# Attention with a routed mixture of experts: another order of work in the odd periods of attention, and on the load queue

## What was changed

TensorE and ScalarE: in odd periods both transposes (T1) come ahead of both value projections (V), and all of them ahead of the transpose of o (OT); before, the second transpose and the second value projection came behind OT. VectorE: in odd periods the selection moves behind `normalise`, the second `lo_of_x` moves ahead of the second normalisation (`norm2`), `lo_of_o` ahead of routing, and `gate` behind routing. ScalarE: the sums of the gate products of tile t - 1 at the end of period t become those of tile t - 2 behind the first copy of period t. SP: the early load of the first item's rows asks for 512 known rows instead of 256, the wait for all stored rows moves from ahead of the items to the padding and the loads that need it, and the padding stores of a long first expert move from behind the first item to behind the second one; the loads of w2 then come right behind the first item.

```diff
--- before.py
+++ after.py
@@ -311,13 +311,9 @@
                 jobs += [("QK", 4 * u + 1), ("QK", 4 * u + 2)]
             if not even and u < NP:
                 if u + 1 < NP:
-                    jobs.append(("T1", 2 * u + 2))
-                jobs.append(("V", 2 * u))
+                    jobs += [("T1", 2 * u + 2), ("T1", 2 * u + 3)]
+                jobs += [("V", 2 * u), ("V", 2 * u + 1)]
             jobs.append(("OT", t))
-            if not even and u < NP:
-                if u + 1 < NP:
-                    jobs.append(("T1", 2 * u + 3))
-                jobs.append(("V", 2 * u + 1))
             return jobs
 
         FIRST = ([("T1", 0), ("T1", 1)] + [("QK", j) for j in range(4)] + [("T1", 2), ("T1", 3), ("V", 0), ("V", 1)])
@@ -453,7 +449,7 @@
             n_early = sp.value_load(early[0:1, 0:1], min_val=0, max_val=T)
             sp.wait_ge(rows_sent, upto(NP - 2))
             sp.wait_ge(t1_done, upto(NT))
-            with sp.If(n_early >= IR):
+            with sp.If(n_early >= 2 * IR):
                 sp.dma_start(xr[:], rows_dram[0:IR, 0:XR].rearrange("(i p) c -> p i c", p=P)).then_inc(ld_rows, 16)
             sp.wait_ge(x2_ready, upto(NT))
             store_x2(slice(NT - TPC, NT))
@@ -485,9 +481,8 @@
                 sp.dma_start(item_g[:], rows_dram[bass.ds(row, IR), XR:XW].rearrange("(i p) c -> p i c", p=P)
                              ).then_inc(ld_item_g, 16)
 
-            sp.wait_ge(rows_sent, upto(NP))
-
             def write_padding():
+                sp.wait_ge(rows_sent, upto(NP))
                 for e in range(E):
 
                     for n in range(2 if e == E - 1 else 1):
@@ -496,13 +491,14 @@
                 sp.wait_ge(pads_out, 16 * (E + 1))
 
 
-            with sp.If(end[0] < 2 * IR):
+            with sp.If(end[0] < 3 * IR):
                 write_padding()
-            with sp.If(n_early < IR):
+            with sp.If(n_early < 2 * IR):
+                sp.wait_ge(rows_sent, upto(NP))
                 load_rows(row_of(0))
 
             def late_padding(first):
-                with sp.If(end[0] >= 2 * IR):
+                with sp.If(end[0] >= 3 * IR):
                     write_padding()
 
             def item(n):
@@ -510,13 +506,10 @@
                 wait_apart(sp, next_kept, upto(n + 1))
                 load_rows(row_of(n + 1))
                 wait_apart(sp, y_gate, upto(IT * n))
+                sp.wait_ge(rows_sent, upto(NP))
                 load_gates(row_of(n))
 
-            def after_first(first):
-                late_padding(first)
-                next_w2(0)
-
-            over_items(sp, counts, 0, item, after_first, lambda first: None, lambda first: next_w1(1))
+            over_items(sp, counts, 0, item, lambda first: next_w2(0), late_padding, lambda first: next_w1(1))
             over_items(sp, counts, 1, item, lambda first: next_w2(1), lambda first: None, lambda first: next_w1(2))
             over_items(sp, counts, 2, item, lambda first: next_w2(2))
             over_items(sp, counts, 3, item)
@@ -758,15 +751,20 @@
                     w1_hi(0)
                 if t == NT - 1:
                     w2_hi(0)
+                routed = select_period(chosen) == t
                 first, *others = [job for job in own_jobs(t) if job[0] in evict]
                 evict[first[0]](first[1])
-                if select_period(chosen) == t:
+                if t >= 2:
+                    sum_logits(t - 2)
+                for kind, n in others:
+                    if routed and (kind, n) in (("V", t + 1), ("OT", t)):
+                        weigh_choice(chosen)
+                        chosen, routed = chosen + 1, False
+                    evict[kind](n)
+                if routed:
                     weigh_choice(chosen)
                     chosen += 1
-                for kind, n in others:
-                    evict[kind](n)
-                if t > 0:
-                    sum_logits(t - 1)
+            sum_logits(NT - 2)
             sum_logits(NT - 1)
             while chosen < NP:
                 weigh_choice(chosen)
@@ -1039,27 +1037,28 @@
 
                 u, even = t // 2 + 1, t % 2 == 0
                 chosen = [w for w in range(NP) if select_period(w) == t]
-                for w in chosen:
-                    select(w)
                 if even and t + 1 < NT:
                     neg_max(t + 1)
                 if t > 0:
                     residual(t - 1)
                 normalise(t)
+                for w in chosen:
+                    select(w)
                 if not even and t + 1 < NT:
                     neg_max(t + 1)
                     if u + 1 < NP:
                         lo_of_x(2 * u + 2)
                 if t + 1 < NT:
                     add_max(t + 1)
+                if not even and u + 1 < NP:
+                    lo_of_x(2 * u + 3)
                 if t > 0:
                     norm2(t - 1)
-                    gate(t - 1)
+                lo_of_o(t)
                 for w in chosen:
                     route(w)
-                lo_of_o(t)
-                if not even and u + 1 < NP:
-                    lo_of_x(2 * u + 3)
+                if t > 0:
+                    gate(t - 1)
 
             dve.wait_ge(rstd1_ready, 1)
             norm1(2)
@@ -1349,16 +1348,14 @@
                         max_scores(t + 1)
                         if u + 1 < NP:
                             job("T1", 2 * u + 2)
+                            job("T1", 2 * u + 3)
                         job("V", 2 * u)
                         move_max(t + 1)
+                        job("V", 2 * u + 1)
                 job("OT", t)
                 for w in range(NP):
                     if select_period(w) == t:
                         count_places(w)
-                if not even and u < NP:
-                    if u + 1 < NP:
-                        job("T1", 2 * u + 3)
-                    job("V", 2 * u + 1)
 
             start_counts(pe, t1_done, qk_done, v_done, mx_done, mt_done, st_done, pv_done, ot_done, pj_done,
                          rt_done, t_done, s1_done, s2_done)
```

## The computation

```python
B, N, C = x.shape                     # 32, 64, 288; c is (32, 288)
mod = silu(c) @ w_adaln + b_adaln
sh_msa, sc_msa, g_msa, sh_mlp, sc_mlp, g_mlp = split(mod, 6)
h = ln(x) * (1 + sc_msa) + sh_msa
q, k, v = split_heads(h @ w_qkv + b_qkv)          # 16 heads
o = softmax(q @ k.T * hd ** -0.5) @ v
x = x + g_msa * (o @ w_proj + b_proj)
xf = (ln(x) * (1 + sc_mlp) + sh_mlp).reshape(-1, C)
gate_logits = xf @ w_gate
top2 logits -> gates = softmax(top2 logits), cw[t, e] = gate or 0
hmid = gelu(xf @ w1[e] + b1[e]); eo = hmid @ w2[e] + b2[e]
return x + g_mlp * sum_e(cw[t, e] * eo[t, e])
```

## Baseline

| | |
|---|---|
| median of 3 runs | 581.94 us (580.16 to 582.96) |
| profiled execution, its own time | 577.66 us |
| its span | 575.9 us |
| mean granted TensorE clock | 0.887 |
| TensorE matmul busy | 476.7 us (83%) |
| VectorE / ScalarE / GpSimd busy | 335.2 / 252.1 / 198.3 us (58 / 44 / 34%) |
| 100 to 250 us (attention): TensorE / VectorE / ScalarE / GpSimd busy | 125.2 / 103.7 / 70.2 / 66.6 us |
| 250 to 300 us (end of attention, first item): TensorE busy, granted clock | 28.2 us, 0.58 |
| 300 to 575 us (experts): TensorE busy, granted clock | 253.6 us, 0.96 |

### One profiled run, no edit

How to read it: one execution, slowest core, us unless ns; L and a number is a source line. 1 busy time by engine, 2 the same in 40 slices (tenths; PEclk the granted TensorE clock), 3 DMA queues, 4 the chain that set the end, 5 groups by cost and what they waited for, 6 DMA issues and landing times.

```text
span 575.9 us, 15444 instructions
## 1 busy us (share of the span) xinstructions
PE 476.7 (83%) x5568; PEld 447.8 (78%) x5568; DVE 335.2 (58%) x836; ACT 252.1 (44%) x576; POOL 198.3 (34%) x232
## 2 busy tenths in 40 slices
PE   0857979787979788873297998998999999999990
PEld 0137978787878787763196998997999999999990
DVE  5362476666757576877746555474674455544451
ACT  1014444444444444562265542774674444444440
POOL 6055033374544543034333232224333222223221
PEclk9958988798988889865589999997999999999996
DMA  8685103943523232354658152565222222232320
GB/s 285 219 185 115 45 2 102 298 111 112 126 95 84 94 83 96 84 202 162 213 189 317 37 178 84 169 198 173 73 61 77 72 83 87 85 87 79 87 73 7
DMA packets 36468, 71.00 MB, mean 123 GB/s; under 512 B 4203, under 2 KB 24813, under 8 KB 36410
## 3 DMA queue, kind: packets, MB, share of 16 engines
q1 hardware_dynamic: 28802, 47.94, 30.0%
q0 software_dynamic: 5872, 20.06, 9.6%
q10 hardware_dynamic: 1736, 2.23, 1.2%
HBM read 49.27 MB, written 21.68 MB: 123 GB/s over the span
## 4 chain that ended last, share of the span: by engine, by line
PE 63%; DVE 11%; issue 9%; DMA 6%; POOL 5%; SPq 2%; ACT 2%; DVEq 0%; POOLq 0%; ACTq 0%
PE ps L1418 20%; PE ps L1405 20%; PE ps L1180 12%; PE ps L1321 6%; POOL rows_scratch L599 2%; DMA w_ada_sb<-in_L_cond_b_adaln_dram 2%; PE ps L1205 2%; DVE y L961 1%; DMA rows_scratch<-pad_rows 1%; PE ps L1198 1%; DVE gated L970 1%; DVE y L959 1%; DMA xr<-rows_scratch 1%; PE ps L1284 1%; DMA rows_scratch<-y,places 1%
## 5 line engine op out<-in xcount | busy, mean ns | idle before, releaser
L1405 PE MATMUL ps<-xT,w1s 128*128 128x256 f32 (+1 forms) x1071 | 133.6, 287 | 9.6 <-issue 5.2
L1405 PEld LDWEIGHTS ps<-xT,w1s 128*128 128x128 f32 (+1 forms) x1071 | 131.8, 196 | 10.7 <-issue 5.9
L1418 PE MATMUL ps<-w2s,hs 128*128 128x288 f32 x918 | 127.5, 298 | 0.0
L1418 PEld LDWEIGHTS ps<-w2s,hs 128*128 128x128 f32 x918 | 123.3, 190 | 0.9 <-DVE hs L1131 0.6
L655 POOL DMA_INDIRECT out_dram<-y_out,item_to x34 | 40.0, 1175 | 167.1 <-DVE y_out L1150 152.6
L1131 DVE TENSOR_TENSOR hs<-h,hs 128x512 fp32r<-128x512 f32 (+1 forms) x85 | 52.5, 637 | 59.1 <-ACT hs L789 59.0
L1180 PE MATMUL ps<-h,wqk 128*128 128x256 f32 (+1 forms) x448 | 67.0, 307 | 16.7 <-DVE h L901 16.7
L1180 PEld LDWEIGHTS ps<-h,wqk 128*128 128x128 f32 (+1 forms) x448 | 62.0, 212 | 18.4 <-DVE ox L901 15.9
L788 ACT ACT_TABLE_LOAD x17 | 21.8, 1283 | 111.1 <-PE ps L1405 111.1
L599 POOL DMA_INDIRECT rows_scratch<-y,places x32 | 35.1, 1097 | 58.9 <-issue 58.9
L788 ACT ACTIVATE h<-ps 128x512 f32<-128x512 f32 (+1 forms) x85 | 47.6, 559 | 16.4 <-PE ps L1405 9.3
(11 more groups left out here) (178 smaller groups left out, 695.9 us busy)
## 6 DMA issues: line engine op xcount, KB each, us to landing
mods<-mods_scratch SPq DMA_DIRECT2D x16, 432.0 KB, 5.9
xr<-rows_scratch SPq DMA_DIRECT2D x18, 360.0 KB, 3.3
w_raw<-in_L_cond_w_dram SPq DMA_DIRECT2D x4, 1296.0 KB, 8.8
item_g<-rows_scratch SPq DMA_DIRECT2D x17, 288.0 KB, 4.3
mods<-mods_scratch SPq DMA_DIRECT2D x16, 288.0 KB, 6.2
w_raw<-in_L_cond_w_dram SPq DMA_DIRECT2D x4, 1152.0 KB
rows_scratch<-pad_rows SPq DMA_DIRECT2D x5, 648.0 KB, 6.9
x_sb<-in_x_dram SPq DMA_DIRECT2D x4, 576.0 KB, 15.2
```

Of the source, the lines that this page charges most:

```text
L1405: last = M(unit_slot(j), w1s[e % 2][rows, a, j, :], xT[rows, b, :], start=(k == 0), stop=(k == len(PAIRS) - 1))
L1418: last = M(ps[:, 4 + i, 0:C], hs[:, a, j, rows], w2s[e % 2][:, b, j, :], start=(j == 0 and k == 0), stop=(j == HJ - 1 and k == 2))
```

## On the chip

The kernel now needs 3.1% less time.

| | before | after |
|---|---|---|
| median | 581.12 us (580.16 to 582.96, 4 runs) | 560.71 us (558.64 to 565.89, 4 runs) |
| ratio | | 0.969, 95% interval 0.963 to 0.975 |
| profiled execution, its own time (span) | 577.66 us (575.9) | 561.27 us (559.5) |
| mean granted TensorE clock | 0.887 | 0.894 |
| VectorE / ScalarE / GpSimd busy | 335.2 / 252.1 / 198.3 us | 333.3 / 252.8 / 199.8 us |

The kernel is 3% faster. VectorE, ScalarE and GpSimd are as busy as before, to within 2 us, and TensorE matmuls take 5.5 us less (476.7 and 471.2), so most of what went is idle time. The two spans differ by 16.4 us and the medians by 20.4 us: the profiled execution of before lay 3.5 us under its median. In later runs the same kernel before took 571.1 to 587.3 us, and the ratios of the experiments compare only the faster executions of both kernels (medians of before: 575.1 and 577.3 us).

The account below looks back on a forecast made before the run. TensorE was taken as busiest in attention but idle at fixed places. Idle time of 22.8 us plus 3.5 on the load queue made 26.3; less 4 and 3, about 19, so 581.94 - 19 gives 563 us, range 552 to 575.

Parts of the forecast that it names:

- The gain is removed idle time, 22.8 us at most.: TensorE in attention: removing waits of 15.2, 4.4 and 3.2 us, with no work left out, gains 22.8 us at most.
- The wait for the split: Head of even periods: key and query products wait for VectorE's second split of h, 15.2 us in six waits.
- the one before the value products: Odd periods: 4.4 us of "issue" wait, read as a late exponential because ScalarE sums the gate products first.
- the one in period 14: Before period 14: the late exponential shows once as a wait of 3.2 us.
- I take off 4 us: Attention, an estimate: selection before odd-period row maxima and later routing make VectorE and GpSimd limits, costing 4 us.
- Another 3 us at the end of the stage: Period 15: selection waits for gate sums behind the last transpose copy, last projection and two routings follow; costs 3 us.
- On the load queue I count 3.5 us: SP queue: padding stores no longer precede the third item's rows, for which TensorE waited 3.58 us; gains 3.5 us.
- The way to slower that was named: GpSimd: late row stores delay normalisations and deviations, 15.2 us return as other waits; near 586 us, slower by over 0.5% 0.05.
- the 7 us of costs: The prediction's deductions: 4 us for selection and later routing in attention, 3 us at the end of the stage.

## Afterwards

### Why the prediction was right in its total, and where its terms missed

The main cause of the measured gain, 581.1 to 560.7 us, is that TensorE no longer waits in attention at two places at once, 15.2 us for the second split of h and up to 7.6 us for the exponential behind the gate sums. Fifteen of the 16.4 us between the two traces had been gained when period 15 began. Another 6.0 us came with the load queue, and 3.5 were lost at the end of the stage. The prediction, 563 us within 552 to 575, named these places, with two sizes clearly off and one dependence between its terms left out.

- **"The gain is removed idle time, 22.8 us at most."** The mechanism held. The wait for the split fell from 15.2 to 0.7 us, the one before the value products vanished, and the one in period 14 fell from 3.2 to 1.2. (The six waits for the split were 1.2 to 3.4 us, not all "2 us and more".) What the sum hid is that its terms are not independent. With only the transposes, the value projections and the second split moved, the kernel took 579.6 us, a ratio of 1.005 (1.001 to 1.010), and had 13.9 us of waits for the exponential in place of the 15.2. With only the sums, the selection and the order of routing, gate product and split of o changed, the ratio was 1.000 (0.995 to 1.005), and 17.9 us of waits for the second split remained. With both, but the old load order, it took 567.7, a ratio of 0.983 (0.973 to 0.993). Both waits hung on the same gate product of VectorE: in period 8 of the kernel before it ended at 162.3 us, the second split at 165.1 and the exponential at 165.2, so with one moved away the other still held the period.
- **"I take off 4 us, because selection stands in front of the row maxima and the routing with its row stores comes later."** Right mechanism, half the size: the stage gained 15.0 of 22.8 us, so 7.8 were given back. The larger part is the GpSimd path. It works in order, and in even periods the reciprocal deviation stood behind four row stores and a row normalisation. VectorE waited 16.4 us in five periods for it (0.7 before), and TensorE 9.3 us for the split of o behind it (2.3 before). Computing the deviation ahead of that normalisation, with nothing else changed, gave 550.0 us and not 560.7, measured in another session; in the traces period 15 began 10.1 us earlier (228.2 and not 238.3). That is more than the 9.3 us of TensorE's wait. The lower clock behind the gaps is the likely rest: behind one of 2.04 us the granted clock was 0.55 and then 0.50, that is 1.2 GHz, and the value products behind the four gaps took 3.61, 2.35, 3.08 and 3.61 us, where they take 2.04 at full clock, 4.5 us more in all; with the deviation computed first, all of them up to 212 us took 2.04. The Trainium skill, "TensorE: Matmul & The Clock Gate", Part 1, says that the clock passes at half or full rate, 1.2 or 2.4 GHz, by how busy the array has been; the trace agrees with the two levels, 0.50 and 1.00. TensorE also waited 3.7 us for the row maxima in three places, and 10.7 us with only the sums, selection and routing changed, which may be the selection's share; that was not tried by itself.
- **The order of gate product and split of o.** The prediction spoke of the routing only. With gate product and routing put back ahead of that split, the changed kernel took 574.9 us, 14 more by medians of two sessions; period 15 began 10.7 us later, and TensorE waited 16.4 us in ten places for this split. So the gain needs the second split early, the split of o early, and the change of the sums and the selection; the last two were tried only together with the split of o, not each by itself.
- **"Another 3 us at the end of the stage."** Right: from the scores of period 15 to the first expert product it took 36.6 us and not 33.1, a loss of 3.5. In the last period the selection stands 3.3 us for gate sums that come behind the last transpose copy, and TensorE 3.7 us for the selection. With the transposes and the second split moved alone the distance was 33.1, with the sums, selection and routing alone 35.8, so the loss belongs to the latter.
- **"On the load queue I count 3.5 us."** Right place, too small. The third item starts 33.4 us after the first and not 39.4, so 6.0; with the load order alone it was 33.0, and with all of the change but the load order 39.0. The 3.58 us counted were the wait itself. The transposes and the second product behind it then ran slower too (8.25 us, 7.65 now), and about 1 us had been gained before the second item's first product. In total time the load order alone could not be told from nothing, 0.998 (0.991 to 1.005), and between the two kernels with the change in attention the medians differ by 7.0 us but the spans by 3.0, in different sessions.
- **The way to slower that was named**, later row stores delaying the deviations on GpSimd, is what did happen, but it gave back only part, 7.8 us with everything else in it. Its price, 586 us, does not follow from its terms: with all 15.2 us back and the 7 us of costs kept, 581.9 - 26.3 + 15.2 + 7 gives 577.8, which is still faster.

That the total came out within 2.3 us is in part luck. Terms too small on both sides offset each other: 3.8 us more was given back in attention, 2.5 more came from the queue. And the forecast gain of 19 us lies between the 16.4 of the two traces and the 20.4 of the medians, which differ by the spread of the kernel before. The Trainium skill, "Perfetto Trace Analysis", Optimization Strategies, advises that where the matmul engine idles for others, the engines that block the critical path are to be optimised. The trace agrees: before, TensorE stood 15.2 us for a split that VectorE did last; after, VectorE itself stood 16.4 us for GpSimd, an engine busy for 36% of the span.

### What to carry to other kernels

In a loop over engines that work in order, look for all chains that hang on the same operation and end close to each other (here 0.1 us apart) before counting one wait as gain: here two halves of a reordering were worth 0% each and 2% together. When a producer is moved earlier, follow what moves later, and look in the list of every engine behind it for a short operation (here 0.8 us) standing behind long ones; moving that one operation made attention another 10.1 us shorter. A change that drowns in the spread of total times can still be read from the distance of two fixed instructions in the trace.

### What the runs showed of the hardware

In the changed kernel one gap of 2.04 us on TensorE was followed by a granted clock of 0.55 and then 0.50 over 5.4 us, though the engine had been fully busy at 1.00 from 180.2 to 190.5 us. Behind all four such gaps of 2.0 to 3.2 us the value products were slower, 2.35 to 3.61 us and not 2.04. The mean clock of 80 to 230 us does not show this: it was 0.87 with these gaps and 0.91 with the reciprocal deviation computed first, but two traces of the old order of attention, one of them with the new load order, had 0.87 and 0.91 too. Four indirect row stores occupy GpSimd for 5.3 us (0.96 to 1.46 us each and 0.30 us between them), more than a row normalisation of 3.4 us.
